# Splitting the projected keys in SBUF on GpSimd instead of in PSUM on ScalarE and VectorE, in a cross-attention and feed-forward kernel

## The chip, the cores and the metric

The kernel runs on one core of one Trainium2 chip. The metric is the device time of one execution in microseconds (us). Times of single instructions are given in us or nanoseconds (ns). The engines are TensorE (PE in the profile; PEld is its weight load), VectorE (DVE), ScalarE (ACT), GpSimd (POOL) and SyncE (SP, which here only issues DMAs).

## The reference

For each of 32 batches there are 56 query rows and 1500 context rows of width 128; attention has 16 heads of width 8. What is computed, cut to what matters:

```python
# _layernorm(x): over the last axis; ctx: [32, 1500, 128]; x: [32, 56, 128]
k = split_heads(ctx @ Wk + bk)
v = split_heads(ctx @ Wv + bv)
q = split_heads(_layernorm(x) @ Wq + bq)
scores = einsum('bhqd,bhkd->bhqk', q, k) / sqrt(8)
x = x + merge_heads(softmax(scores) @ v) @ Wo + bo
# only expert 1 of the 16 has a gate above rounding (its logit is 100)
x = x + relu(_layernorm(x) @ W1[1] + b1[1]) @ W2[1] + b2[1]
```

All inputs and the output are float32.

## The kernel before

The kernel is written engine by engine: each engine has its own program, and semaphores alone order them. The core of it is a pipeline over batches. A **step** works for one batch b on its scores, exponents and weighted sums of values, for b+1 on the maxima of its scores and its value projection, and for b+2 on the transposes and the key projection. There are 34 steps, numbered from -2 to 31; step -2 has only the work of b+2 and step -1 only that of b+1 and b+2. In a step the 1500 context rows are 12 tiles of 125, and three units of 500 for the keys. A step has four slots of six score products each (`SLOTS`, `SU`), and the maxima, transposes and projections stand at fixed places between these (`MX_PLACES`, `T_AT`, `K_AT`, `V_AT`). All engines follow the same order by hand.

**Keys.** A key unit is a float32 product of 500 columns on TensorE (`project_k`, L405 to L411), with one result bank for each unit. The scores use float32r operands, so that precision is kept by splitting: a key is the sum of a float32r value `k_hi` and a remainder `k_lo`. ScalarE reads the bank, adds the bias and writes `k_hi` (`store_k_hi`, L640, instruction at L645). VectorE then reads the same bank again and writes `k_lo` as bank plus bias minus `k_hi` (`store_k_lo`, L813, instruction at L816); the places of its three calls among the maxima are in `K_LO_AT`. Until `k_lo_stored` has counted the unit, TensorE can't use that bank again: that is what the waits on it in `transpose_ctx`, `project_k`, `project_v` and ahead of `turn_sums` are for.

**Packing.** SyncE copies both parts into `k_pack` by DMA: rows 0 to 31 and 32 to 63 hold `k_hi` of one group of four heads, rows 64 to 95 `k_lo`. There are four groups and two parts (units 0 and 1; unit 2), three DMAs for each group and part, so 12 for a part and 24 for a batch (L251), all in one queue and in this order. Behind the 24 of one batch SyncE issues the load of the next context (`load_ctx`, L234). From step 0 on the DMAs of a part wait for `k_pack_ready`, which GpSimd counts up; in steps -2 and -1 they wait for `k_lo_stored` itself.

**GpSimd** in a step copies `q_mx` to `q_pack` (L313), makes two masked products `q_diag` from the split queries (L318), issues 12 DMAs that spread `q_diag` into `q_mx` (L332), and then waits, for each part, on `k_lo_stored` and on the scores that still read the old `k_pack`, and counts up `k_pack_ready` (L335 to L340).

**Maxima.** 24 products of 500 columns per step (`score_max`, L432) go through three banks; VectorE takes the maximum of each (`reduce_max`, L793), and a product waits for the reduction three before it. Group g of `k_pack` is first read by maximum number 2g. Then VectorE makes the shift from the maxima in six short instructions (`split_shift`, L796 to L811), TensorE spreads it (L440), and the scores of the next step can begin.

Of the kernel before, what the change touches and what calls it, by code (L numbers as in the profile page):

```python
# [19 lines left out]
F32 = mybir.dt.float32  # L20
F32R = mybir.dt.float32r
BF16 = mybir.dt.bfloat16
ALU = mybir.AluOpType
# [19 lines left out]
def xattn_ffn_kernel(nc, x, ctx, Wk, bk, Wv, bv, Wq, bq, Wo, bo, W1, b1, W2, b2, out):  # L43
# [42 lines left out]
                 (1, 1, 1, 1, 0, 0, 0, 0, 0))  # L86
    MX_FIRST = [sum(sum(c) for c in MX_COUNTS[:s]) for s in range(SLOTS + 1)]
    assert MX_FIRST[-1] == MX
    K_LO_AT = {(1, 5): 0, (2, 0): 1, (2, 5): 2}
    O_AT = {0: 0, 1: 1, 2: 2}  # L90
    PARTS = ((0, 2), (2, UN))

    with ExitStack() as es:
# [6 lines left out]

        ctx_rows = sb("ctx_rows", [KP, 2, KT, D])
        ctx_t = sb("ctx_t", [D, 2, SK])
        k_hi = sb("k_hi", [D, SK], F32R)
        k_lo = sb("k_lo", [D, SK], F32R)
        k_pack = sb("k_pack", [128, 2, G, SK], F32R)
# [61 lines left out]
        rows_spread, rows_stored, row_added = sem("rows_spread"), sem("rows_stored"), sem("row_added")  # L167
        ctx_loaded = [sem("ctx_loaded0"), sem("ctx_loaded1")]
        ctx_transposed, ctxt_stored = sem("ctx_transposed"), sem("ctxt_stored")
        k_projected, k_hi_stored, k_lo_stored = sem("k_projected"), sem("k_hi_stored"), sem("k_lo_stored")  # L170
        gate = sem("gate")
        q_diag_made, q_copied, k_pack_ready = sem("q_diag_made"), sem("q_copied"), sem("k_pack_ready")
        q_packed = [sem(f"q_packed{g}") for g in range(G)]
# [45 lines left out]
        @block.sync  # L219
        def _(sp):  # L220
            sp.dma_start(x_sb[:], x_dram).then_inc(x_loaded, 16)
            for dst, src in ((wq_sb, Wq), (bq_sb, col(bq)), (wk_sb, Wk), (bk_sb, col(bk))):
                sp.dma_start(dst[:], src).then_inc(qk_loaded, 16)

            def load_rest():
                for dst, src in ((wv_sb, Wv), (wo_sb, Wo), (w1_sb, W1[EXPERT]), (bv_sb, col(bv)),
                                 (bo_row, row(bo)), (b2_row, row(b2[EXPERT]))):
                    sp.dma_start(dst[:], src).then_inc(w_loaded, 16)
                sp.dma_start(w2_sb[:], W2[EXPERT].rearrange("(h p) o -> p h o", p=128)).then_inc(w_loaded, 16)
                for h in range(2):  # L230
                    sp.dma_start(b1_sb[:, h:h + 1], col(b1[EXPERT, 128 * h:128 * h + 128])).then_inc(w_loaded, 16)

            def load_ctx(b):
                sp.dma_start(ctx_rows[:, b.par], ctx_dram[b.n]).then_inc(ctx_loaded[b.par], 16)  # L234

            def step(b):
                b2_, b3_ = b.plus(2), b.plus(3)
                if inside(b, 3) and inside(b, 1):
                    sp.wait_ge(ctx_transposed, UN * (b.n + 2))
                    load_ctx(b3_)  # L240
                if not inside(b, 2):
                    return
                for part, (lo, hi) in enumerate(PARTS):
                    cols = slice(UC * lo, UC * hi)
                    if inside(b):
                        sp.wait_ge(k_pack_ready, len(PARTS) * b2_.n + part + 1)
                    else:
                        sp.wait_ge(k_lo_stored, UN * b2_.n + hi)
                    for g in range(G):
                        for term, k in enumerate((k_hi, k_hi, k_lo)):  # L250
                            sp.dma_start(k_pack[R * term:R * term + R, b2_.par, g, cols].bitcast(F32),  # L251
                                         k[R * g:R * g + R, cols].bitcast(F32)).then_inc(k_packed[part][g], 16)

            load_ctx(Batch(0, 0))
            load_ctx(Batch(0, 1))
            load_rest()
            steps(sp, step, 4)
            for n in range(len(TB)):
                lo, hi = TB[n]
                sp.wait_ge(y_stored, n + 1)  # L260
                sp.dma_start(out_dram[:, lo:hi], xn[:, lo:hi]).then_inc(out_stored, 16)
            sp.wait_ge(out_stored, 16 * len(TB))

        @block.gpsimd
        def _(pool):
# [35 lines left out]
            pool.wait_ge(mask_made, 1)  # L301
            pool.wait_ge(q_lo_stored, 1)

            def step(b):
                b1_, b2_ = b.plus(1), b.plus(2)
                if inside(b, 1):

                    for g in range(G):
                        pool.wait_ge(q_packed[g], 16 * PACKS * (b1_.n + 1))
                    if inside(b, -1):  # L310
                        pool.wait_ge(scored, 2 * KT * b.n)
                    pool.sem_inc(gate, 1)
                    nc.gpsimd.tensor_copy(q_pack[0:3 * R, b1_.par], q_mx[:, b1_.par].bitcast(F32)).then_inc(q_copied, 1)  # L313
                if not inside(b, 2):
                    return

                for part, q in enumerate((q_hi, q_lo)):
                    nc.gpsimd.tensor_tensor(  # L318
                        q_diag[:, part],
                        q[:, bass.ds(b2_.n, 1), :].bitcast(F32).broadcast_to([D, HG, SQ]),  # L320
                        head_mask[:].rearrange("p (i o) -> p i o", o=1).broadcast_to([D, HG, SQ]),
                        ALU.mult).then_inc(q_diag_made, 1)

                pool.wait_ge(q_diag_made, 2 * (b2_.n + 1))
                if inside(b):
                    pool.wait_ge(max_scored, MX * (b.n + 1))
                    pool.wait_ge(q_copied, b.n + 1)
                pool.sem_inc(gate, 1)

                for g in range(G):  # L330
                    for term, part in enumerate((0, 1, 0)):
                        pool.dma_start(q_mx[R * term:R * term + R, b2_.par, g].bitcast(F32),  # L332
                                       q_diag[R * g:R * g + R, part].rearrange("p i q -> p (i q)").bitcast(F32)
                                       ).then_inc(q_packed[g], 16)
                for _, hi in PARTS:  # L335

                    pool.wait_ge(k_lo_stored, UN * b2_.n + hi)
                    if inside(b):
                        pool.wait_ge(scored, 2 * KT * b.n + 2 * UT * hi)
                    pool.sem_inc(k_pack_ready, 1)  # L340
# [4 lines left out]
        def _(pe):  # L345
# [42 lines left out]
            def transpose_ctx(b, b2_, u):  # L388
                bank = T_UNIT[u]
                if u == 0:  # L390
                    pe.wait_ge(ctx_loaded[b2_.par], 16 * (b2_.k + 1))
                    if inside(b):
                        pe.wait_ge(v_stored, UN * (b.n + 1))
                    elif inside(b, 1):
                        pe.wait_ge(k_lo_stored, UN * b2_.n)
                elif u == 1 and inside(b, -2):
                    pe.wait_ge(attn_stored, b.n - 1)
                elif u == 2:
                    pe.wait_ge(ctxt_stored, UN * b2_.n + 1)
# [5 lines left out]
            def project_k(b, b2_, u):  # L405
                if u < 2:
                    pe.wait_ge(ctxt_stored, UN * b2_.n + u + 2)
                else:
                    pe.wait_ge(k_lo_stored, UN * b2_.n + 1)
                mm(ps[:, K_UNIT[u], 0:UC], wk_sb[:], ctx_t[:, b2_.par, UC * u:UC * u + UC],  # L410
                   start=True, stop=True).then_inc(k_projected, 1)  # L411

            def project_v(b, b1_, u):
                if u:
                    pe.wait_ge(v_stored, UN * b1_.n + u)
                elif inside(b, 2):
                    pe.wait_ge(k_lo_stored, UN * (b.n + 2) + 2)
                for s in range(UT):
                    t = UT * u + s
                    last = mm(ps[0:KP, V_UNIT[u], D * s:D * s + D], ctx_t[:, b1_.par, KP * t:KP * t + KP], wv_sb[:],  # L420
# [70 lines left out]
            def step(b):  # L491
# [19 lines left out]
                for slot in range(SLOTS):  # L511
                    for n in range(SU):
                        if n == 2:
                            maxima(slot, "sums")
                            if slot == LAST and inside(b, -1):
                                if inside(b, 2):
                                    pe.wait_ge(k_lo_stored, UN * (b2_.n + 1))
                                turn_sums(bm)
                            maxima(slot, "attend")

# [76 lines left out]
        def _(act):  # L597
# [39 lines left out]
                copy(ctx_t[:, b2_.par, UC * u:UC * u + UC],  # L637
                     ps[:, T_UNIT[u], 0:UC]).then_inc(ctxt_stored, 1)

            def store_k_hi(b, b2_, u):  # L640
                act.wait_ge(k_projected, UN * b2_.n + u + 1)
                if inside(b, 1) and u % 2 == 0:
                    for g in range(G):
                        act.wait_ge(k_packed[u // 2][g], 16 * PACKS * (b.n + 2))
                nc.scalar.activation(k_hi[:, UC * u:UC * u + UC], ps[:, K_UNIT[u], 0:UC],  # L645
                                     ACT.Identity, bias=bk_sb[:]).then_inc(k_hi_stored, 1)

            def step(b):
                b1_, b2_ = b.plus(1), b.plus(2)
                def stores(slot, when):  # L650
                    if inside(b, 2):
                        for u in T_AT.get((slot, when), ()):
                            store_ctx_t(b, b2_, u)
                        for u in K_AT.get((slot, when), ()):
                            store_k_hi(b, b2_, u)
                    if inside(b, 1):
                        for u in V_AT.get((slot, when), ()):
                            store_v(b, b1_, u)
# [57 lines left out]
        def _(dve):  # L716
# [93 lines left out]
                dve.wait_ge(shift_step, 5 * b1_.n + 5)  # L810
                vec.tensor_copy(shift[:, :, 2], rest2[:]).then_inc(shift_split, 1)  # L811

            def store_k_lo(b2_, u):  # L813
                dve.wait_ge(k_hi_stored, UN * b2_.n + u + 1)
                cols = slice(UC * u, UC * u + UC)
                vec.scalar_tensor_tensor(k_lo[:, cols], ps[:, K_UNIT[u], 0:UC], bk_sb[:],  # L816
                                         k_hi[:, cols].bitcast(F32), ALU.add, ALU.subtract).then_inc(k_lo_stored, 1)

            def step(b):
                bm, b1_, b2_ = b.plus(-1), b.plus(1), b.plus(2)  # L820
                for slot in range(SLOTS):
                    if slot == 0 and inside(b, -1):
                        store_acc(bm)
                    for n in range(MX_FIRST[slot], MX_FIRST[slot + 1]):
                        at = slot, n - MX_FIRST[slot]
                        if at in K_LO_AT and inside(b, 2):
                            store_k_lo(b2_, K_LO_AT[at])
                        if at == (LAST, sum(MX_COUNTS[LAST][:3])) and inside(b, -1):
                            invert_sums(bm)
                        if inside(b, 1):  # L830
# [76 lines left out]
```

## Time and profile before

| | before |
|---|---|
| median of 3 runs | 860.12 us (859.45 to 861.3) |
| profiled execution, first to last instruction (span) | 858.9 us |
| PE busy | 828.9 us (97%) |
| DVE busy | 682.5 us (79%) |
| ACT busy | 553.9 us (64%) |
| POOL busy | 267.3 us (31%) |
| granted TensorE clock, mean | 0.992 of full |
| chain that ended last | PE 94%, DVE 3%, DMA 1%, ACT 1% |

The profile holds one execution. Busy time is the time in which an engine runs instructions; idle time in front of an instruction is put down to the engine or DMA whose semaphore came last (its releaser). The ends of PE's instructions are modelled, so a busy PE may still be slower than its peak. The chain that ended last is followed back from the last instruction, at each step to what released it or to the instruction ahead of it on its engine. The span is 1.2 us shorter than the median of the runs; what is around it is not in the trace.

### The profile page before, as it was taken

The page shows a single profiled execution, that of the slowest core. Times are in us where ns is not written, and L with a number is a line of the kernel's source. Part 1 is how long each engine was busy: PE and PEld are TensorE (multiplying, and loading weights), DVE is VectorE, ACT ScalarE, POOL GpSimd, SP SyncE. Part 2 cuts the span into 40 slices and gives each one's busy share as a digit, 9 for nine tenths or more (in the row PEclk, how much of TensorE's full clock was granted, in tenths as well). Part 3 has the DMA queues.
Part 4 walks back from the last instruction along what each step waited for, and adds up shares of the span by engine and source line. Part 5 has one row for each costly group of instructions (what it writes and reads, how often), then busy time and mean ns, then how long its engine had stood idle before and what let it go on. Part 6 is the DMA issues. An engine that isn't in the chain of part 4 may idle for free.

```text
span 858.9 us, 29928 instructions
## 1 busy us (share of the span) xinstructions
PE 828.9 (97%) x10448; PEld 685.2 (80%) x10448; DVE 682.5 (79%) x1354; ACT 553.9 (64%) x1116; POOL 267.3 (31%) x506
## 2 busy tenths in 40 slices
PE   2889999999999999999999999999999999999998
PEld 1467888888888888888888888888888888888876
DVE  6677888787888888788888888888887878888855
ACT  1536666666766676767666767666667676766663
POOL 6632223333322233333222333332233333222000
PEclk9989999999999999999999999999999999999999
DMA  4565555455555544655555456555554555554101
GB/s 139 140 173 124 144 139 139 130 151 139 144 136 140 139 129 131 153 140 142 136 141 135 131 134 151 140 141 136 143 133 129 141 146 142 140 137 109 37 3 44
DMA packets 58719, 112.11 MB, mean 131 GB/s; under 512 B 19490, under 2 KB 42404, under 8 KB 58692
## 3 DMA queue, kind: packets, MB, share of 16 engines
q1 hardware_dynamic: 46404, 100.72, 45.7%
q0 software_dynamic: 12288, 11.03, 5.2%
q8 instruction: 17, 0.28, 0.1%
q14 instruction: 10, 0.08, 0.0%
HBM read 26.02 MB, written 0.92 MB: 31 GB/s over the span
## 4 chain that ended last, share of the span: by engine, by line
PE 94%; DVE 3%; DMA 1%; ACT 1%; issue 0%; POOL 0%; SPq 0%; POOLq 0%; ACTq 0%
PE ps L432 23%; PE ps L455 20%; PE ps L470 19%; PE ps L420 10%; PE ps L410 9%; PE ps L401 5%; PE ps L440 2%; PE ps L487 2%; DMA k_pack<-k_lo 1%; PE ps L479 1%; DVE mx L793 1%; PE ps L567 1%; PE ps L575 1%; DVE ident_bf L746 1%; PE ps L361 1%
## 5 line engine op out<-in xcount | busy, mean ns | idle before, releaser
L793 DVE TENSOR_REDUCE mx<-ps 112x1 f32<-112x500 f32 x768 | 475.0, 670 | 50.3 <-PE ps L432 44.4
L622 ACT ACTIVATE probs<-ps 125x448 f32<-125x448 f32 x768 | 378.8, 550 | 194.8 <-PE ps L455 193.9
L432 PE MATMUL ps<-k_pack,q_mx 96*112 96x500 f32 x768 | 357.5, 467 | 3.8 <-DVE mx L793 2.4
L455 PEld LDWEIGHTS ps<-q_pack,k_pack 128*125 128x125 f32 x1536 | 265.1, 189 | 47.7 <-ACT probs L622 24.4
L455 PE MATMUL ps<-q_pack,k_pack 128*125 128x224 f32 x1536 | 287.0, 279 | 1.7 <-ACT probs L622 1.7
L332 POOL DMA_DIRECT2D q_mx<-q_diag x384 | 189.8, 502 | 30.0 <-POOL q_diag L318 22.4
L313 POOL CAST q_pack<-q_mx 96x896 fp32r<-96x896 f32 x32 | 29.7, 927 | 490.8 <-PE ps L455 480.4
L432 PEld LDWEIGHTS ps<-k_pack,q_mx 96*112 96x112 f32 x768 | 136.3, 178 | 53.3 <-DVE mx L793 31.0
L470 PE MATMUL ps<-probs,v_ext 125*32 125x112 f32 (+1 forms) x6144 | 173.7, 261 | 0.0
L470 PEld LDWEIGHTS ps<-probs,v_ext 125*32 125x32 f32 (+1 forms) x6144 | 141.3, 104 | 26.6 <-issue 22.4
L420 PE MATMUL ps<-wv_sb,ctx_t 128*125 128x128 f32 x768 | 103.1, 277 | 0.0
L410 PE MATMUL ps<-ctx_t,wk_sb 128*128 128x500 f32 x192 | 97.2, 589 | 0.7 <-DVE k_lo L816 0.7
L420 PEld LDWEIGHTS ps<-wv_sb,ctx_t 128*125 128x125 f32 x768 | 91.5, 188 | 3.0
L645 ACT ACTIVATE k_hi<-ps,bk_sb 128x500 fp32r<-128x500 f32 x96 | 65.3, 680 | 38.1 <-PE ps L410 38.1
L816 DVE SCALAR_TENSOR_TENSOR k_lo<-ps,bk_sb,k_hi 128x500 fp32r<-128x500 f32 x96 | 70.5, 735 | 24.3 <-ACT k_hi L645 22.3
L631 ACT COPY v_ext<-ps 125x512 f32<-125x512 f32 x96 | 56.4, 587 | 27.9 <-PE ps L420 26.4
L637 ACT COPY ctx_t<-ps 128x500 f32<-128x500 f32 x96 | 53.4, 587 | 9.2 <-PE ps L401 5.7
L401 PE MATMUL ps<-ident,ctx_rows 125*128 125x125 f32 x384 | 54.8, 282 | 0.0
L401 PEld LDWEIGHTS ps<-ident,ctx_rows 125*128 125x128 f32 x384 | 46.6, 148 | 3.9 <-issue 1.5
L773 DVE COPY acc_sb<-ps 128x224 f32<-128x224 f32 x32 | 12.5, 392 | 41.8 <-PE ps L470 41.8
L410 PEld LDWEIGHTS ps<-ctx_t,wk_sb 128*128 128x128 f32 x192 | 32.1, 193 | 3.6 <-DVE k_lo L816 1.5
L835 DVE CAST q_pack<-ps 32x448 fp32r<-32x448 f32 x32 | 20.1, 629 | 16.7 <-PE ps L440 16.7
(81 smaller groups left out, 363.1 us busy)
## 6 DMA issues: line engine op xcount, KB each, us to landing
k_pack<-k_hi SPq DMA_DIRECT2D x256, 125.0 KB, 2.3
ctx_rows<-in_ctx_dram SPq DMA_DIRECT2D x32, 750.0 KB
k_pack<-k_lo SPq DMA_DIRECT2D x128, 125.0 KB, 2.3
k_pack<-k_hi SPq DMA_DIRECT2D x256, 62.5 KB, 2.0
q_mx<-q_diag POOLq DMA_DIRECT2D x384, 28.0 KB, 1.9
k_pack<-k_lo SPq DMA_DIRECT2D x128, 62.5 KB, 2.0
x_sb<-in_x_dram SPq DMA_DIRECT2D x1, 896.0 KB, 5.4
out_dram<-xn SPq DMA_DIRECT2D x3, 256.0 KB, 2.3
```

Source lines behind the costliest of these rows:

```text
L332: pool.dma_start(q_mx[R * term:R * term + R, b2_.par, g].bitcast(F32), q_diag[R * g:R * g + R, part].rearrange("p i q -> p (i q)").bitcast ...
L401: last = nc.tensor.transpose(ps[:, bank, KP * s:KP * s + KP], ctx_rows[:, b2_.par, UT * u + s], ident[0:KP, 0:KP])
L410: mm(ps[:, K_UNIT[u], 0:UC], wk_sb[:], ctx_t[:, b2_.par, UC * u:UC * u + UC], start=True, stop=True).then_inc(k_projected, 1)
L420: last = mm(ps[0:KP, V_UNIT[u], D * s:D * s + D], ctx_t[:, b1_.par, KP * t:KP * t + KP], wv_sb[:], start=True, stop=True)
L432: mm(ps[0:PC, X_BANK[n % len(X_BANK)], 0:UC], q_mx[:, b1_.par, p // 2, PC * (p % 2):PC * (p % 2) + PC], k_pack[0:3 * R, b1_.par, p // 2, U ...
L455: last = mm(ps[0:KP, S_BANK[half], GC * g:GC * g + GC], k_pack[:, b.par, 2 * half + g, KP * t:KP * t + KP], q_pack[:, b.par, 2 * half + g] ...
L470: last = mm(ps[R * j:R * j + hi - lo, O_BANK, PC * i:PC * i + PC], v_ext[:, b.par, t, j, lo:hi], probs[0:KP, 2 * (t % RING) + j // 2, GC * ...
L622: nc.scalar.activation(probs[0:KP, 2 * (t % RING) + half], ps[0:KP, S_BANK[half], 0:HALF], ACT.Exp, scale=SCALE).then_inc(exped, 1)
L631: copy(dst, src).then_inc(v_stored, 1)
L645: nc.scalar.activation(k_hi[:, UC * u:UC * u + UC], ps[:, K_UNIT[u], 0:UC], ACT.Identity, bias=bk_sb[:]).then_inc(k_hi_stored, 1)
L793: vec.tensor_reduce(mx[:, n % PAIRS, n // PAIRS:n // PAIRS + 1], ps[0:PC, X_BANK[n % len(X_BANK)], 0:UC], AX.X, ALU.max).then_inc(max_redu ...
L816: vec.scalar_tensor_tensor(k_lo[:, cols], ps[:, K_UNIT[u], 0:UC], bk_sb[:], k_hi[:, cols].bitcast(F32), ALU.add, ALU.subtract).then_inc(k_ ...
```

## The change

ScalarE evacuates the key bank once, in full float32, to a new SBUF tile `k_full`. GpSimd then makes `k_hi` (a copy that rounds to float32r) and `k_lo` (`k_full` minus `k_hi`) from SBUF. VectorE's three instructions per step are gone. The three units are split in GpSimd's program at the place where it waited for `k_lo_stored`, behind its 12 DMA issues; the wait for the old `k_pack` DMAs moves from ScalarE to GpSimd with the writing of `k_hi`. TensorE's waits for a free key bank are now on ScalarE's store.

```diff
-    K_LO_AT = {(1, 5): 0, (2, 0): 1, (2, 5): 2}
+        k_full = sb("k_full", [D, SK])
...
                     else:
-                        sp.wait_ge(k_lo_stored, UN * b2_.n + hi)
+                        sp.wait_ge(k_lo_made, UN * b2_.n + hi)
...
+            def split_keys(b, b2_, u):
+                cols = slice(UC * u, UC * u + UC)
+                pool.wait_ge(k_stored, UN * b2_.n + u + 1)
+                if inside(b, 1) and u % 2 == 0:
+                    for g in range(G):
+                        pool.wait_ge(k_packed[u // 2][g], 16 * PACKS * (b.n + 2))
+                pool.sem_inc(gate, 1)
+                nc.gpsimd.tensor_copy(k_hi[:, cols], k_full[:, cols]).then_inc(k_hi_made, 1)
+                pool.wait_ge(k_hi_made, UN * b2_.n + u + 1)
+                nc.gpsimd.tensor_tensor(k_lo[:, cols], k_full[:, cols], k_hi[:, cols].bitcast(F32),
+                                        ALU.subtract).then_inc(k_lo_made, 1)
...
-                for _, hi in PARTS:
-
-                    pool.wait_ge(k_lo_stored, UN * b2_.n + hi)
+                for lo, hi in PARTS:
+                    for u in range(lo, hi):
+                        split_keys(b, b2_, u)
+                    pool.wait_ge(k_lo_made, UN * b2_.n + hi)
                     if inside(b):
                         pool.wait_ge(scored, 2 * KT * b.n + 2 * UT * hi)
                     pool.sem_inc(k_pack_ready, 1)
...
                 else:
-                    pe.wait_ge(k_lo_stored, UN * b2_.n + 1)
+                    pe.wait_ge(k_stored, UN * b2_.n + 1)
                 mm(ps[:, K_UNIT[u], 0:UC], wk_sb[:], ctx_t[:, b2_.par, UC * u:UC * u + UC],
...
-            def store_k_hi(b, b2_, u):
+            def store_k(b, b2_, u):
                 act.wait_ge(k_projected, UN * b2_.n + u + 1)
-                if inside(b, 1) and u % 2 == 0:
-                    for g in range(G):
-                        act.wait_ge(k_packed[u // 2][g], 16 * PACKS * (b.n + 2))
-                nc.scalar.activation(k_hi[:, UC * u:UC * u + UC], ps[:, K_UNIT[u], 0:UC],
-                                     ACT.Identity, bias=bk_sb[:]).then_inc(k_hi_stored, 1)
+                if inside(b, 1):
+                    act.wait_ge(k_lo_made, UN * (b.n + 1) + u + 1)
+                nc.scalar.activation(k_full[:, UC * u:UC * u + UC], ps[:, K_UNIT[u], 0:UC],
+                                     ACT.Identity, bias=bk_sb[:]).then_inc(k_stored, 1)
...
-            def store_k_lo(b2_, u):
-                dve.wait_ge(k_hi_stored, UN * b2_.n + u + 1)
-                cols = slice(UC * u, UC * u + UC)
-                vec.scalar_tensor_tensor(k_lo[:, cols], ps[:, K_UNIT[u], 0:UC], bk_sb[:],
-                                         k_hi[:, cols].bitcast(F32), ALU.add, ALU.subtract).then_inc(k_lo_stored, 1)
...
-                        if at in K_LO_AT and inside(b, 2):
-                            store_k_lo(b2_, K_LO_AT[at])
```

The waits of TensorE in `transpose_ctx`, `project_v` and ahead of `turn_sums` change from `k_lo_stored` to `k_stored` in the same way, with the same counts.

## Rows read from the trace of the kernel before

**Rows 1.** Busy time by stretch: us and instruction counts per engine, PEclk, DMA share, GB/s.

```profile
110.00:210.00 100.00, 100.00 (x1300) 83.72 (x1298) 82.25 (x159) 68.16 (x140) 32.71 (x63) 1.00 0.55 141
```

**Rows 2.** Waits of PE's weight loads, 66 to 795 us: total us, times, longest.

```profile
PEld ps L432 <- DVE mx L793: 24.9, 121, 0.2
...
PEld ps L432 <- issue: 17.9, 88, 0.4
```

**Rows 3.** Timeline of one step, all engines: start, duration, engine, line, operation [idle before <-releaser].

```profile
402.84 5.93 POOL L332 DMA_DIRECT2D q_mx<-q_diag  x12 [0.71 <-POOL q_diag L318]
...
403.54 5.12 DVE L793 TENSOR_REDUCE mx<-ps 112x1 f32<-112x500 f32 x8
...
410.29 0.18 PEld L432 LDWEIGHTS ps<-k_pack,q_mx 96*112 96x112 f32 x1 [0.23 <-DVE mx L793]
...
412.65 0.69 ACT L645 ACTIVATE k_hi<-ps,bk_sb 128x500 fp32r<-128x500 f32 x1
...
416.24 1.15 SPq L251 DMA_DIRECT2D k_pack<-k_hi  x2
...
417.26 0.68 ACT L645 ACTIVATE k_hi<-ps,bk_sb 128x500 fp32r<-128x500 f32 x1 [0.45 <-PE ps L410]
...
421.79 0.42 DVE L779 TENSOR_TENSOR inv_mask<-inv_sum,block_mask 112x256 f32<-112x256 f32 x1
...
424.54 0.93 POOL L313 CAST q_pack<-q_mx 96x896 fp32r<-96x896 f32 x1 [15.78 <-PE ps L455]
```

**Rows 4.** The chain that ended last, in order of time: start, us, what.

```profile
5.03 5.20 DVE ident_bf L746
...
45.03 10.68 DMA k_pack<-k_lo
...
73.17 0.74 DVE k_lo L816
```

**Rows 5.** Timelines of POOL, SP and PE in steps -2 and -1.

```profile
23.17 6.07 POOL L332 DMA_DIRECT2D q_mx<-q_diag  x12 [0.67 <-POOL q_diag L318]
...
26.27 1.24 SPq L251 DMA_DIRECT2D k_pack<-k_hi  x2
...
41.83 0.48 SPq L234 DMA_DIRECT2D ctx_rows<-in_ctx_dram  x1
43.84 1.14 SPq L251 DMA_DIRECT2D k_pack<-k_hi  x2
...
37.24 0.94 PE L432 MATMUL ps<-k_pack,q_mx 96*112 96x500 f32 x3
...
39.39 1.00 PE L410 MATMUL ps<-ctx_t,wk_sb 128*128 128x500 f32 x2
```

**Rows 6.** Groups of instructions by line and shape: busy us, mean ns | idle before.

```profile
L816 DVE SCALAR_TENSOR_TENSOR k_lo<-ps,bk_sb,k_hi 128x500 fp32r<-128x500 f32 x96 | 70.5, 735 | 24.3 <-ACT k_hi L645 22.3
...
L313 POOL CAST q_pack<-q_mx 96x896 fp32r<-96x896 f32 x32 | 29.7, 927 | 490.8 <-PE ps L455 480.4 <-DVE k_lo L816 7.5 <-DMA q_mx<-q_diag 2.8
L318 POOL TENSOR_TENSOR q_diag<-q_hi,head_mask 128x224 fp32r<-128x224 f32 x32 | 17.7, 554 | 6.2 <-DVE q_lo L756 6.2
...
L297 POOL MEMSET k_pack<- 32x6000 f32 x2 | 10.2, 5135 | 0.1
...
L272 POOL MEMSET probs<- 128x448 f32 x1 | 0.5, 467 | 0.0
...
L293 POOL TENSOR_SCALAR_AFFINE_SELECT mask_parts<-mask_parts 128x16 f32<-128x16 f32 x1 | 0.2, 216 | 0.1
...
L270 POOL MEMSET eps<- 128x1 f32 x1 | 0.1, 99 | 0.0
```

**Rows 7.** Busy time by stretch at the start, columns as in the first group.

```profile
54.00:58.00 4.00, 3.61 (x17) 3.03 (x17) 1.26 (x2) 2.23 (x6) 2.75 (x6) 0.54 0.78 203
...
66.00:90.00 24.00, 23.55 (x314) 19.40 (x313) 18.44 (x35) 16.49 (x34) 7.89 (x15) 1.00 0.54 128
```

**Rows 8.** Issue to landing of the 12 k_pack DMAs issued from 26.27 to 34.2 us.

```profile
DMA to landing us min/median/max: 2.4/2.9/3.3
```

More of the change, by code:

```diff
@@ L169, in xattn_ffn_kernel @@
         ctx_transposed, ctxt_stored = sem("ctx_transposed"), sem("ctxt_stored")
-        k_projected, k_hi_stored, k_lo_stored = sem("k_projected"), sem("k_hi_stored"), sem("k_lo_stored")
+        k_projected, k_stored, k_hi_made, k_lo_made = (
+            sem(n) for n in ("k_projected", "k_stored", "k_hi_made", "k_lo_made"))
         gate = sem("gate")
@@ L394, in transpose_ctx @@
                     elif inside(b, 1):
-                        pe.wait_ge(k_lo_stored, UN * b2_.n)
+                        pe.wait_ge(k_stored, UN * b2_.n)
                 elif u == 1 and inside(b, -2):
@@ L416, in project_v @@
                 elif inside(b, 2):
-                    pe.wait_ge(k_lo_stored, UN * (b.n + 2) + 2)
+                    pe.wait_ge(k_stored, UN * (b.n + 2) + 2)
                 for s in range(UT):
@@ L516, in step @@
                                 if inside(b, 2):
-                                    pe.wait_ge(k_lo_stored, UN * (b2_.n + 1))
+                                    pe.wait_ge(k_stored, UN * (b2_.n + 1))
                                 turn_sums(bm)
@@ L654, in stores @@
                         for u in K_AT.get((slot, when), ()):
-                            store_k_hi(b, b2_, u)
+                            store_k(b, b2_, u)
                     if inside(b, 1):
@@ L811, in split_shift @@
                 vec.tensor_copy(shift[:, :, 2], rest2[:]).then_inc(shift_split, 1)
-            def store_k_lo(b2_, u):
-                dve.wait_ge(k_hi_stored, UN * b2_.n + u + 1)
-                cols = slice(UC * u, UC * u + UC)
-                vec.scalar_tensor_tensor(k_lo[:, cols], ps[:, K_UNIT[u], 0:UC], bk_sb[:],
-                                         k_hi[:, cols].bitcast(F32), ALU.add, ALU.subtract).then_inc(k_lo_stored, 1)
             def step(b):
-                bm, b1_, b2_ = b.plus(-1), b.plus(1), b.plus(2)
+                bm, b1_ = b.plus(-1), b.plus(1)
                 for slot in range(SLOTS):
```

## The prediction, made before the changed kernel ran

> **What bounds the kernel now.** I read the busy time by stretch first, then the waits of PE, then one step in the timeline, and last the chain through the first 90 us, where the picture differs. From step 1 on PE has no idle time: 100.00 of 100 us [rows 1], and the chain through a step consists of PE alone. The DVE work that the change takes away matters only if PE is waiting for DVE. The waits seem to say that it does: 24.9 us of weight loads of the maxima (L432) idle until DVE's reduction, 121 times, never over 0.2 us [rows 2]. But the same loads idle 88 times until nothing at all (17.9 us, "issue") [rows 2]. One instance shows that the label is empty: at 410.29 the load of maximum 10 is put down to DVE [rows 3]. It needs reduction 7, the last of the eight that began at 403.54 and ended at 408.66 [rows 3], 1.4 us before its 0.23 us of idle time began. The load followed a key product that kept the array busy. So in a step PE is the bound and DVE has room, with k_lo in it.
>
> In steps -2 to 0 it is different. There the first maxima of a batch wait for `k_pack`, and the chain has one DMA of 10.68 us, issued at 45.03, behind which PE begins batch 1's maxima [rows 4]. Before it SP issues 24 packing DMAs for batch 0 from 26.27 to 41.83, one context load, and batch 1's from 43.84 [rows 5].
>
> **The change part by part.**
>
> *Removed:* 96 DVE instructions of 735 ns, 70.5 us [rows 6]. In the steady steps their cover is PE, so I count nothing. In step 0 the chain goes through one of them (0.74 us at 73.17) [rows 4], and PE has 0.45 us of idle time between 66 and 90 [rows 7]; that is the most it can give back there: -0.45 us, once.
>
> *ScalarE's store* has the same shape and source bank: no change. Its new wait is for a split of the batch before, a whole step earlier. TensorE's bank waits end with ScalarE's store instead of DVE's, about 0.7 us earlier; with PE never idle in a step that is worth nothing.
>
> *Added on GpSimd:* per unit one copy of 128x500 and one two-input subtraction. Neither stands in the trace.
> - Copy: L313 takes 927 ns for 896 columns [rows 6]. The memsets of 448 columns and 1 column, 467 and 99 ns [rows 6], give 0.82 ns per column, so 927 - 396 x 0.82 = 0.60 us, which I take since L313 is the same kind of instruction. Bounds: in proportion, 0.52; no saving, 0.93.
> - Subtraction: L318 takes 554 ns for 224 columns [rows 6]. With 0.10 us fixed (the 1-column memset) the rest grows to 1.01, so 1.10 us, nearest to the only two-input row. Bounds: only the memset's slope on the added 276 columns, 0.78; in proportion, 1.24.
> - The wait between them: GpSimd's wait for its own result ahead of L293 idles it 0.1 us [rows 6]; ahead of the DMA issues 0.71 [rows 3]. I take 0.10; bounds 0 and 0.71.
>
> A unit is 1.80 us (1.30 to 2.88).
>
> *In a steady step* this lies beside other work. GpSimd is done with its DMA issues at 402.84 + 5.93 = 408.77 and next has work at 424.54 [rows 3]. ScalarE stores unit 1 by 413.34; unit 0, one unit of work earlier, is through by about 413.8, so unit 1 is split by 415.6, ahead of SP's issue at 416.24, which the scores set anyway [rows 3]. Were it late, at 2.88 a unit by about 0.6 us, the first consumer is the next step's first maximum, near 427.4. (A step is 24.4 us: the copy at 424.54, 0.93 us, two products of 0.55 and a wait of 0.71 put the next DMA issues at 427.28, after 402.84; the first reduction at 403.54 has a product of 0.5 ahead of it.) The group issued at 416.24 lands near 420.4, with three issues and the 2.9 us of [rows 8]. That slack is 7 us. Unit 2 is stored at 417.94 and split by 419.7, 4.8 us before GpSimd's next copy [rows 3]. So the steady cost is nothing.
>
> *In steps -2 and -1* nothing covers it, since the split stands behind the DMA issues in GpSimd's queue. For batch 0 these end at 23.17 + 6.07 = 29.24 [rows 5], whereas before, VectorE's `k_lo` let SP begin at 26.27. Two units more: 29.24 + 3.60, so SP begins at 32.9, +6.6 us.
> - SP's own queue: 24 issues in 41.83 - 26.27 = 15.56 us, then the context load of about 0.5 us: free for batch 1 at 49.0.
> - Through the maxima: the twelfth issue, group 3's `k_lo`, comes 11/24 of 15.56 = 7.1 us after the first, at 40.0, and lands 2.9 us later [rows 8], at 42.9. Maximum 6 needs it; before it ran at about 37.5, second of the three from 37.24 [rows 5]. Key unit 0 of batch 1 follows 1.9 us behind (39.39) [rows 5], so at 44.8; product 1.00, store 0.69, split 1.80: 48.3. Unit 1's store is done by then (a product 1.3 us later, 47.8), and its split ends at 50.1. GpSimd's own DMA issues for batch 1 end well before 44.8.
> - The later one holds: batch 1's packing begins at 50.1 instead of 43.84, +6.3. The context load stays about 3 us ahead of the critical DMA, so I keep its landing at 10.68 us, and PE begins batch 1's maxima +6.3 us later.
>
> From there on PE has no slack in which to make it up. Sum: +6.3 - 0.45 = +5.8 us. Against the span, 858.9 + 5.8 = 864.7; with the 1.2 us between span and median that the kernel before has, **866.0 us**. With 1.30 us a unit the same path gives +4.2 - 0.45 = +3.8 (863.9); with 2.88 it gives +10.6 - 0.45 = +10.1 (870.2).
>
> The clock is a smaller doubt. PE ran at 0.54 of full speed in 54 to 58 us [rows 7], between the levels 2.4 and 1.2 GHz, after idling behind the shift and for the DMA. It will now idle some 3 us longer at that place; 4 us more at the low level would cost about 2 us. I take nothing and keep it for the high end.
>
> **The rivals.**
>
> *A. The 10.68 us landing does not come back.* The 12 packing DMAs of [rows 8] took 2.4 to 3.3 us each, so without the crowd of that moment the packed keys would come in time, and the maxima of batch 0 become the bound. These start 5.4 us late at number 6, but DVE, which paces them, is rid of three instructions of 0.735 us: 5.4 - 2.2 - 0.45 = +2.8, so 862.9 us. For it: none of the twelve issued a few us earlier is near so long. Against it: the same context load goes ahead of it in the same queue.
>
> *B. DVE's relief reaches PE in the steady steps (faster).* Then the 24.9 us of [rows 2] are true waits of PE, and without k_lo they go: 866.0 - 24.9 = 841.1. It makes the kernel faster from the point where over 5.8 us, a quarter of them, are true. Against it: the instance at 410.29 and PE's 100.00 of 100 us.
>
> *C. GpSimd and VectorE lock each other out in every step (much slower).* VectorE's cast at 5.03 took 5.20 us [rows 4], to the end of the first of GpSimd's memsets of 5.1 us [rows 6]: one held the other up for a whole instruction. The split's last instruction would have to overlap VectorE's two-input work from 421.79 on (L779, then the shift) [rows 3], which ends just as PE needs it. Unit 2 starts at 417.94, so that needs over 3.8 us a unit; then a hit of 1.1 us in some 29 steps gives 866 + 32 = 898. At 1.80 us it is 2 us clear. The Trainium skill, "SBUF — State Buffer", section "Who interferes with whom", says that a VectorE instruction with two SBUF inputs contends with a GpSimd instruction that reads SBUF, and that the later one is fully blocked rather than slowed; by that rule reductions and copies out of PSUM are safe, and those are what VectorE does from 412 to 420. The trace agrees on the blocking with the 5.20 us.
>
> *D. The change relieves nothing PE waits for, and GpSimd's order costs nothing either.* That would be 860.1. Against it: 29.24 is later than 26.27 before any split has run.
>
> **How the numbers follow.** My forecast has 0.68, with its own range 863.9 to 870.2. A has 0.14, B 0.08, C 0.05, D 0.05. A measurement of this kernel tells about 0.2% (1.7 us) from no change, so "same" is 858.4 to 861.8: D, and the low edge of A (with 1.30 us a unit, +1.7). Faster is B, 0.08; same 0.07; slower 0.85. The range is 861.5 to 870.5: the forecast's bounds, stretched down through A; B, C and D lie outside it.
>
> **What would show each step.** Right: DVE busy about 612 us; POOL about 96 x 1.7 = 163 us more; SP's first packing DMA at 32 to 35 us and batch 1's at 48 to 54; step length unchanged, with PE at 100 of 100 in 110 to 210; the whole loss inside the first 70 us. Wrong: a shorter or longer steady step (B, C); batch 1's first `k_lo` landing within 4 us of its issue (A); SP beginning near 26 (D); a unit outside 1.3 to 2.9 us.

## The result, and the profile after

The changed kernel takes 866.15 us (median of 4 runs, 864.02 to 866.41) against 859.93 beside it: ratio 1.0064, 95% interval 1.0049 to 1.0079. It is slower, at the size forecast. The profiled execution took 866.06 us, its span is 864.2 us, 5.3 more than before.

First the steady steps. Busy time by stretch of the changed kernel (span, then busy us and instruction counts of PE, PEld, DVE, ACT, POOL, then granted clock, DMA share, GB/s):

```profile
58.00:66.00 8.00, 6.52 (x27) 5.85 (x27) 2.46 (x4) 3.74 (x8) 4.38 (x9) 0.50 0.87 204
...
110.00:210.00 100.00, 100.00 (x1306) 83.72 (x1309) 75.46 (x147) 68.23 (x139) 54.98 (x87) 1.00 0.55 140
...
110.00:800.00 690.00, 690.00 (x9026) 576.75 (x9026) 519.45 (x1010) 470.49 (x954) 376.33 (x589) 1.00 0.54 138
```

In 110 to 210 PE is at 100.00, as in [rows 1]; DVE fell from 82.25 to 75.46 there and POOL rose from 32.71 to 54.98, and PE took no notice of either. The waits of PE's weight loads from 66 to 795 us (total, times, longest) say the same:

```profile
PEld ps L446 <- DVE mx L806: 24.8, 120, 0.2
...
PEld ps L446 <- issue: 17.6, 88, 0.2
```

Before, these were 24.9 us, 121 times, and 17.9 us, 88 times [rows 2]. DVE lost three instructions a step and the idle time put down to it did not move by a measurable amount, while PE itself has no idle time in 110 to 800: these waits of the weight loads cost PE nothing, as the instance at 410.29 had said [rows 3].

The groups of the two new instructions and of the maxima's reduction in the changed kernel (busy us, mean ns | idle before, releaser):

```profile
L806 DVE TENSOR_REDUCE mx<-ps 112x1 f32<-112x500 f32 x768 | 478.8, 673 | 129.4 <-PE ps L446 120.9
...
L312 POOL CAST k_hi<-k_full 128x500 fp32r<-128x500 f32 x96 | 57.7, 601 | 173.4 <-ACT k_full L658 101.6
L314 POOL TENSOR_TENSOR k_lo<-k_full,k_hi 128x500 fp32r<-128x500 f32 x96 | 120.6, 1256 | 7.8
```

The copy is the forecast 0.60 us; the subtraction is 1.26 us, just over the upper bound of 1.24. DVE's reductions now idle 120.9 us for PE, where in the trace of before it is 44.4: DVE waits for PE, not PE for DVE.

The loss is at the start. The chain that ended last in the changed kernel, in order of time (start, us, what):

```profile
23.16 4.86 POOL q_mx L345 x10
...
29.23 0.61 POOL k_hi L312
29.93 1.24 POOL k_lo L314
...
31.79 1.25 POOL k_lo L314
33.06 0.60 SPq L252
...
36.24 2.33 DMA k_pack<-k_lo
...
43.22 1.27 DVE mx L806 x2
...
45.02 0.85 PE ps L424 x2
...
49.32 1.26 POOL k_lo L314
50.59 0.51 SPq L252
...
51.78 9.18 DMA k_pack<-k_lo
61.09 0.73 PE ps L446
```

Read it downwards: GpSimd's DMA issues, two splits behind them, SP at 33.06 in place of 26.27, batch 1's key product at 45.02, two more splits, SP at 50.59 in place of 43.84 [rows 5]. Then one long landing, 9.18 us where it was 10.68 [rows 4], and PE begins batch 1's maxima at 61.09. One link is not the forecast's: the chain comes to the key product at 45.02 from the sixth packing DMA of batch 0, issued at 36.24 and landed at 38.57, through PE's own work and two reductions of DVE. The twelfth landed near 42.75 (42.9 in the forecast), just as PE came to maximum 6, and no idle time of PE is put down to it.

Three places on PE fix the account. The same rows of PE's timeline, before and after (start, duration): the first maximum of batch 1, then the first context product (exponents times values; L470, now L484), which marks PE's pace from there on, and the one that stands at 81.43 before the change.

```profile
55.84 0.73 PE L432 MATMUL ps<-k_pack,q_mx 96*112 96x500 f32 x1 [0.39 <-DMA k_pack<-k_lo]
...
62.86 1.36 PE L470 MATMUL ps<-probs,v_ext 125*32 125x112 f32 x48
...
81.43 1.36 PE L470 MATMUL ps<-probs,v_ext 125*32 125x112 f32 x48
```

```profile
61.09 0.73 PE L446 MATMUL ps<-k_pack,q_mx 96*112 96x500 f32 x1 [1.48 <-DMA k_pack<-k_lo]
...
68.71 1.36 PE L484 MATMUL ps<-probs,v_ext 125*32 125x112 f32 x48
...
86.89 1.36 PE L484 MATMUL ps<-probs,v_ext 125*32 125x112 f32 x48
```

PE is 5.25 us late at the first, 5.85 at the second, and 5.46 at the third (86.89 for 81.43); the span ends 5.3 later. So +5.25 for the late packing, +0.60 in a stretch in which the granted clock is 0.50 (58 to 66 in the first fence; before, 0.54 in 54 to 58 [rows 7]), -0.39 in step 0, and -0.2 to the end. The medians differ by more, 6.2 us: the traced execution of the kernel before lay above their median (an execution with the same span of 858.9 us took 860.88).

### The profile page after: what moved, and what is told of

It reads as the page before. It is cut to its first block, busy times and chain, and to the rows that moved or that the text cites. A ratio compares the mean times of both kernels' runs of the same rounds, so it can differ in the third digit from the quotient of the medians.

```text
span 864.2 us, 30087 instructions
## 1 busy us (share of the span) xinstructions
PE 830.1 (96%) x10448; PEld 684.3 (79%) x10448; DVE 626.6 (73%) x1258; ACT 556.0 (64%) x1116; POOL 443.9 (51%) x698
## 4 chain that ended last, share of the span: by engine, by line
PE 92%; DVE 2%; POOL 2%; DMA 1%; ACT 1%; issue 1%; SPq 0%; POOLq 0%; DVEq 0%; ACTq 0%
PE ps L446 23%; PE ps L469 20%; PE ps L484 19%; PE ps L434 10%; PE ps L424 9%; PE ps L415 5%; PE ps L454 2%; PE ps L501 2%; DMA k_pack<-k_lo 1%; PE ps L493 1%; PE ps L581 1%; PE ps L589 1%; POOL q_mx L345 1%; DVE ident_bf L759 1%; DVE xn L749 1%
## 5 line engine op out<-in xcount | busy, mean ns | idle before, releaser
L806 DVE TENSOR_REDUCE mx<-ps 112x1 f32<-112x500 f32 x768 | 478.8, 673 | 129.4 <-PE ps L446 120.9
L484 PE MATMUL ps<-probs,v_ext 125*32 125x112 f32 (+1 forms) x6144 | 173.7, 261 | 0.0
L484 PEld LDWEIGHTS ps<-probs,v_ext 125*32 125x32 f32 (+1 forms) x6144 | 141.3, 104 | 26.7 <-issue 22.4
L312 POOL CAST k_hi<-k_full 128x500 fp32r<-128x500 f32 x96 | 57.7, 601 | 173.4 <-ACT k_full L658 101.6
L314 POOL TENSOR_TENSOR k_lo<-k_full,k_hi 128x500 fp32r<-128x500 f32 x96 | 120.6, 1256 | 7.8
L658 ACT ACTIVATE k_full<-ps,bk_sb 128x500 f32<-128x500 f32 x96 | 65.1, 678 | 38.4 <-PE ps L424 38.4
## 6 DMA issues: line engine op xcount, KB each, us to landing
k_pack<-k_hi SPq DMA_DIRECT2D x256, 62.5 KB, 2.0
k_pack<-k_lo SPq DMA_DIRECT2D x128, 62.5 KB, 2.1
```

Source lines behind the costliest of these rows:

```text
L312: nc.gpsimd.tensor_copy(k_hi[:, cols], k_full[:, cols]).then_inc(k_hi_made, 1)
L314: nc.gpsimd.tensor_tensor(k_lo[:, cols], k_full[:, cols], k_hi[:, cols].bitcast(F32), ALU.subtract).then_inc(k_lo_made, 1)
L484: last = mm(ps[R * j:R * j + hi - lo, O_BANK, PC * i:PC * i + PC], v_ext[:, b.par, t, j, lo:hi], probs[0:KP, 2 * (t % RING) + j // 2, GC * ...
L658: nc.scalar.activation(k_full[:, UC * u:UC * u + UC], ps[:, K_UNIT[u], 0:UC], ACT.Identity, bias=bk_sb[:]).then_inc(k_stored, 1)
L806: vec.tensor_reduce(mx[:, n % PAIRS, n // PAIRS:n // PAIRS + 1], ps[0:PC, X_BANK[n % len(X_BANK)], 0:UC], AX.X, ALU.max).then_inc(max_redu ...
```

## The experiments

My theory after this: all of the loss, and nothing else, arises in steps -2 and -1, where the split stands behind GpSimd's DMA issues; the steady steps are unmoved since PE is the bound. Rivals: part of the loss, or a hidden gain, in the steady steps; or a landing that is long by itself and decides alone. Each time below is given against the kernel before, run beside it.

**1. Step -2 as before the change, GpSimd from step -1 on.** ScalarE stores `k_hi` and VectorE subtracts out of PSUM for batch 0 alone.

```diff
-                    for u in range(lo, hi):
-                        split_keys(b, b2_, u)
+                    if inside(b, 1):
+                        for u in range(lo, hi):
+                            split_keys(b, b2_, u)
...
+                if not inside(b, 1) and inside(b, 2):
+                    for u in range(UN):
+                        store_k_lo(b.plus(2), u)
...
```

> Only step -2 is as before: ScalarE writes k_hi from PSUM and VectorE k_lo; from step -1 on GpSimd splits. Theory (the loss is the late start of the packing behind GpSimd's DMA issues in steps -2 and -1): SP packs batch 0 from 26.3 us, batch 1 from about 44.9 (GpSimd's DMA issues end near 40.7, two splits of 1.9 us behind the store at 41.1), PE begins batch 1's maxima at 55.6 to 56.5 us, total 859 to 861. Rival (the loss is spread over the steady steps, 31 x 0.17 us): 866 as in the changed kernel.

Measured 856.67 us against 859.71 (ratio 0.9958, 0.9942 to 0.9973), span 855.9: faster than both kernels, about 9 us under the changed one, and faster than the 859 to 861 expected. PE's timeline of this kernel (the shift of batch 0, batch 1's first maximum, the first context product):

```profile
51.28 0.83 PE L455 MATMUL ps<-ident_bf,shift 112*32 112x112 bf16 x8 [2.22 <-DVE shift L826]
...
55.11 0.45 PE L447 MATMUL ps<-k_pack,q_mx 96*112 96x500 f32 x1 [0.18 <-DMA q_mx<-q_diag]
...
60.87 1.36 PE L485 MATMUL ps<-probs,v_ext 125*32 125x112 f32 x48
```

With SP starting at 26.53 the 5.25 us are gone, and 2 us more: the first context product is at 60.87, before the change at 62.86. The shift of batch 0 is spread at 51.28, before at 52.90, because VectorE has no `k_lo` between the maxima of step -1. Of the 2 us, 0.73 show at batch 1's first maximum (55.11 for 55.84). The other 1.26 lie between the two rows, which are 5.76 us apart here and 7.02 before: the granted clock is 0.90 in 54 to 58 and 1.00 in 58 to 62 here, 0.54 and 0.61 before. PE did not wait for `k_pack` here; how much the relief is worth without the clock is not shown. In the changed kernel the relief is there too (maximum 6 of batch 0 is some 5.3 us late there, the shift only 3.65, 56.55 for 52.90), but hidden behind the wait for `k_pack`. The prediction had counted it only for rival A.

**2. Steps -2 and -1 both as before, GpSimd from step 0 on.** This takes away VectorE's relief in step -1 and keeps all later ones.

```diff
-                    if inside(b, 1):
+                    if inside(b):
                         for u in range(lo, hi):
                             split_keys(b, b2_, u)
...
+                        if at in K_LO_AT and inside(b, 2) and not inside(b):
+                            store_k_lo(b.plus(2), K_LO_AT[at])
...
```

> Steps -2 and -1 both as before the change (ScalarE's k_hi and VectorE's k_lo out of PSUM); GpSimd splits from step 0 on. Theory: the version with only step -2 as before gained 3.0 us of span because VectorE, relieved of three two-input subtractions in step -1, ended batch 0's maxima at 49.40 in place of 51.36. Without that relief batch 0's maxima end near 51.3 again, and only step 0's relief is left, about 0.4 us: 859.0 to 859.9 us. Rival: the gain came from step 0 and later, and stays: 856 to 857.5 us.

Measured 859.27 us against 859.52 (0.9991, 0.9981 to 1.0001), as expected. So the first experiment's gain comes from step -1, and 30 steps split by GpSimd are worth nothing that can be measured.

**3. Two units split ahead of the DMA issues** in steps -2 and -1, everything else as in the change.

```diff
+                early = 0 if inside(b) else 2
+                for u in range(early):
+                    split_keys(b, b2_, u)
...
-                    for u in range(lo, hi):
+                    for u in range(max(lo, early), hi):
                         split_keys(b, b2_, u)
```

> GpSimd still splits everything, but in steps -2 and -1 units 0 and 1 are split ahead of the 12 DMA issues; nothing else differs. Theory: SP packs batch 0 from 28.3 us (store of unit 0 at 24.5 and two splits of 1.9 us) and batch 1 from 45 to 46; total 860.5 to 862. Rival (the cost is the split itself in these steps, wherever it stands): 865 or more. Rival (steady steps): 866.

Measured 863.20 us (1.0032, 1.0021 to 1.0044): half the loss is back, less than expected. The chain shows where the rest stayed:

```profile
28.61 0.60 SPq L252
...
31.80 3.64 DMA k_pack<-k_lo
...
47.45 0.51 SPq L252
...
48.64 10.71 DMA k_pack<-k_lo
...
59.48 0.73 PE ps L450
```

SP starts 4.45 us earlier than in the changed kernel (28.61), but batch 0's landing is 1.3 us longer (3.64 for 2.33), and batch 1's 1.5 longer (10.71 for 9.18), so PE gains only 1.6 us at batch 1's first maximum. The place in GpSimd's queue is the cause of the late start; why both landings are longer, this run does not show.

**4. The long landing: the context load ahead of it.** The forecast kept 10.68 us because the same 750 KB load stands ahead in the same queue. Four kernels move that load. In the changed kernel, for batch 2, it goes into step -2, ahead of batch 0's packing:

```diff
-                if inside(b, 3) and inside(b, 1):
+                if isinstance(b.n, int) and b.n == -2:
+                    sp.wait_ge(ctx_transposed, UN)
+                    load_ctx(Batch(1, 0))
+                elif inside(b, 3) and inside(b, 1) and inside(b):
```

> The changed kernel with one edit: the context load for batch 2 is issued in step -2, ahead of batch 0's packing, instead of between the packings of batches 0 and 1. Theory (the long landing of batch 1's first k_lo is the context load ahead of it in the queue): landing 2.3 to 3.5 us in place of 9.2, PE begins batch 1's maxima at 59.6 to 60 (then right behind the scores) instead of 61.1, total about 864.8. Rival (the landing is long for another reason, such as GpSimd's own DMAs or the packing's own traffic): landing 8 to 10 us, total 866.

Measured 861.87 us (1.0014, 1.0001 to 1.0026), 4.3 us under the changed kernel and more than expected. Issue to landing of batch 1's packing, first in the changed kernel, then in this one (KB each, median us to landing), and this one's busy time from 58 to 66:

```profile
k_pack<-k_hi SPq DMA_DIRECT2D x6, 125.0 KB, 3.5
k_pack<-k_lo SPq DMA_DIRECT2D x3, 125.0 KB, 7.8
```

```profile
k_pack<-k_hi SPq DMA_DIRECT2D x7, 125.0 KB, 2.4
k_pack<-k_lo SPq DMA_DIRECT2D x3, 125.0 KB, 2.3
```

```profile
58.00:66.00 8.00, 7.79 (x91) 6.95 (x90) 5.06 (x8) 5.75 (x12) 4.30 (x9) 0.89 0.65 171
```

and PE's timeline (first maximum of batch 1, first context product):

```profile
59.92 0.38 PE L449 MATMUL ps<-k_pack,q_mx 96*112 96x500 f32 x1
...
64.89 1.36 PE L487 MATMUL ps<-probs,v_ext 125*32 125x112 f32 x48
```

The landing is short, and PE begins batch 1's maxima at 59.92 right behind its scores; that is 1.2 us earlier than in the changed kernel, as rival A's mechanism has it. The other 2.6 us of the 3.8 at the context product (64.89 for 68.71) lie between the two rows: 5.0 us from first maximum to context product here, at a clock of 0.89 in 58 to 66, and 7.6 in the changed kernel at 0.50, the 1.2 GHz level. PE stood 2.22 us for the shift in both kernels; in the changed one it then stood another 1.48 us for the DMA, and its clock stayed low until 67, here only until 60. The kernel before spent 7.0 us there too, which is why only 0.60 shows in the comparison.

The same edit in the kernel before the change:

> The kernel before with the context load for batch 2 issued in step -2 ahead of batch 0's packing, and nothing else. Theory: the long landing goes, but PE waited only 0.39 us for it in the kernel before, so 859.5, 0.1 to 0.5 us less. Rival (the landing holds the whole chain): 852.

Measured 866.37 us against 861.19 (1.0059, 1.0035 to 1.0082): slower, where a little faster was expected. Here batch 0's packing follows the load by 3.4 us (22.11 to 25.54), not by 10.6, and it is now this packing that lands late. Its issues from 24 to 35 us:

```profile
k_pack<-k_hi SPq DMA_DIRECT2D x8, 125.0 KB, 4.1
k_pack<-k_lo SPq DMA_DIRECT2D x4, 125.0 KB, 8.7
```

Before, the second figure is 3.0 there, and 10.0 at batch 1; in this kernel batch 1's is 2.4. PE waits 5.1 us for batch 0's keys. (The trace is of the shortest of its runs, 862.82, so it shows the mechanism and not the whole price.)

And the same edit on top of experiment 1:

> Both edits together: step -2 as before the change, and the context load for batch 2 ahead of batch 0's packing. Theory: packing of batch 1 from 44.9 us lands within 3 us, so that the maxima and shift of batch 0 set the time, which VectorE does about 2 us faster without k_lo; PE begins batch 1's maxima near 53.5, total 857 to 858, below the kernel before. Rival (landing stays long): 860.

Measured 860.97 us (1.0017, 1.0003 to 1.0030), missed for the same reason: `k_lo` of batch 0 lands 9.1 us (median) after its issue, and PE waits 5.3 us for it.

Last, experiment 1 with the load between the two parts of batch 0's packing, so that all three distances stand in one trace:

```diff
-                if inside(b, 3) and inside(b, 1):
+                if inside(b, 3) and inside(b, 1) and inside(b):
...
+                    if part and not inside(b, 1):
+                        sp.wait_ge(ctx_transposed, UN)
+                        load_ctx(Batch(1, 0))
```

> Step -2 as before the change, GpSimd from step -1, and the ctx load of batch 2 issued between the two parts of batch 0's packing, near 34 us, in place of 41.8. Theory (the packing that follows the 750 KB load lands late): batch 1's k_lo packing, some 11 us behind the load, lands within 4 us of its issue in place of 8.5; batch 0's second part, right behind the load, lands about 9 us after its issue, near 43 to 44 us. TensorE reaches batch 1's maxima no earlier than its scores allow, near 54.9, so the total is 856 to 858 us. Rival (that landing is long whatever load stands ahead): 8 to 9 us for batch 1's k_lo, and 856.7 us; the landing tells them apart, not the time.

Measured 861.19 us (1.0015, 1.0003 to 1.0027). Its issues ahead of the load, from 24 to 33 us; right behind it (at 33.74), from 34 to 42; and from 44 to 52; then the chain that ended last, where the second of them holds PE up:

```profile
k_pack<-k_lo SPq DMA_DIRECT2D x3, 125.0 KB, 3.1
...
k_pack<-k_lo SPq DMA_DIRECT2D x4, 62.5 KB, 9.8
...
k_pack<-k_lo SPq DMA_DIRECT2D x3, 125.0 KB, 3.4
```

```profile
35.45 11.81 DMA k_pack<-k_lo
47.31 1.18 PE ps L450 x2
```

The landings came as the theory said: 3.1 ahead of the load, 9.8 right behind it, 3.4 some 11 us behind it. The time did not: the part behind the load landed at 47.3 and not at 43 to 44, and PE stood 4.4 us for it. A late landing is set by the load ahead and not by the batch, and a load that is moved hands it to the packing that comes a few microseconds behind. Where the next packing came 10.6 us behind (the first of these four kernels), it landed in 2.3 to 2.4 us.

Two more readings of these traces. From the load's issue to the landing of the first `k_lo` behind it, 12.7 to 14.3 us pass in seven of them (10.9 in that of experiment 2), although that `k_lo` was issued anywhere from 1.7 to 4.8 us (5.3) behind the load. And the delay is not one of SP's queue alone: of GpSimd's `q_mx` copies, which go through another queue, the latest of the next twelve behind the load takes 6.7 to 8.8 us in the same seven traces, and 1.8 to 3.4 in the twelves that have no load shortly ahead. How the load delays both is not shown.

**5. The steady steps.** In the kernel before, `k_lo` is cut to one column from step 0 on, so VectorE is relieved and GpSimd has nothing added.

```diff
-                cols = slice(UC * u, UC * u + UC)
-                vec.scalar_tensor_tensor(k_lo[:, cols], ps[:, K_UNIT[u], 0:UC], bk_sb[:],
+                n_cols = 1 if inside(b) else UC
+                cols = slice(UC * u, UC * u + n_cols)
+                vec.scalar_tensor_tensor(k_lo[:, cols], ps[:, K_UNIT[u], 0:n_cols], bk_sb[:],
...
```

> The kernel before, with VectorE's k_lo instruction cut to one column from step 0 on (the remainder of the later batches is left out), so VectorE is relieved and GpSimd gets nothing. Theory (PE never waits for VectorE in a steady step): 859.4, that is 0.4 us less at most, all of it in step 0. Rival (the 24.9 us of PE's waits put down to VectorE are true): 835 to 853.

Measured 860.75 us against 861.19 (0.9993, 0.9969 to 1.0017), and in its trace:

```profile
110.00:800.00 690.00, 690.00 (x9025) 576.07 (x9027) 532.44 (x1095) 468.47 (x954) 215.62 (x411) 1.00 0.54 138
```

DVE is down by 35 us here (567.56 before) and PE stays at 690.00 of 690: rival B falls.

Then the split done twice, and three times, in every step from 0 on (the extra ones into tiles that nothing reads):

```diff
+                if inside(b):
+                    for e in range(1):
...
+                        nc.gpsimd.tensor_copy(spare_hi[:], k_full[:, cols]).then_inc(spare, 1)
...
+                        nc.gpsimd.tensor_tensor(spare_lo[:], k_full[:, cols], spare_hi[:].bitcast(F32),
+                                                ALU.subtract).then_inc(spare, 1)
```

> From step 0 on every unit is split twice, the first time into spare tiles, so a unit takes 3.75 us on GpSimd; steps -2 and -1 as in the changed kernel. Theory (steady steps have some 2 us of room ahead of VectorE's two-input work, over 4 us ahead of GpSimd's next copy, and 7 us for the packing): unit 2 ends at the edge of the room, so 866 to 868 (0 to 0.1 us a step). Rival (GpSimd's work already sits on the path in steady steps): 1.9 us or more a step, 925 or more. Rival (lock between the engines at its full price of about 1 us a step): 895.

Measured 936.84 us (1.0891, 1.0853 to 1.0928), where I had expected next to nothing. One step's end in the timeline, POOL and DVE, and then PE's waits from 110 to 800 (total, times, longest):

```profile
431.04 1.25 POOL L323 TENSOR_TENSOR spare_lo<-k_full,spare_hi 128x500 fp32r<-128x500 f32 x1
431.22 1.36 DVE L805 TENSOR_TENSOR inv_mask<-inv_sum,block_mask 112x256 f32<-112x256 f32 x1
...
433.11 1.26 POOL L327 TENSOR_TENSOR k_lo<-k_full,k_hi 128x500 fp32r<-128x500 f32 x1
433.50 0.91 DVE L829 CAST shift<-neg_max 112x8 bf16<-112x8 f32 x1
```

```profile
PE ps L467 <- DVE shift L837: 41.4, 26, 2.2
```

VectorE's `inv_mask` takes 1.36 us where it has 0.42 alone, the cast of the shift 0.91 where it has 0.18, and each ends just behind GpSimd's subtraction. Over all steps the mean of `inv_mask` is 1.18 us (0.43 in the changed kernel), that of the first cast of the shift 0.89 (0.19), and that of its third cast 0.73 (0.19). PE then waits for the shift, 41.4 us in 26 waits, and for nothing else in this stretch; so it is the lock, though the time lies in the range of the rival with GpSimd's own work on the path. Over 30 steps the loss is (935.0 - 864.2)/30 = 2.4 us a step. The Trainium skill, "SBUF — State Buffer", § "Who interferes with whom", says that where VectorE and GpSimd contend for their shared port pair, as they can in a VectorE instruction with two SBUF inputs or a cast, the one that issues later is fully blocked; these rows agree.

With the split three times:

> As the run with two splits, with three: 5.6 us a unit. GpSimd's work per step is then 0.9 + 1.1 + 0.7 + 5.9 + 16.8 = 25.5 us against a step of 24.6, so GpSimd becomes the bound or blocks VectorE's shift: theory 1 to 4 us a step, 895 to 990. Rival (GpSimd never reaches PE): 866 to 868.

Measured 982.06 us (1.1402, 1.1359 to 1.1444), as expected: now GpSimd's queue is the bound in part, and PE waits 38.2 us in 75 waits for `k_pack` beside 25.8 us for the shift.

How near the changed kernel comes to this is in its own steady step (POOL, SP and DVE):

```profile
416.89 0.60 POOL L312 CAST k_hi<-k_full 128x500 fp32r<-128x500 f32 x1 [2.98 <-ACT k_full L658]
...
418.78 0.59 POOL L312 CAST k_hi<-k_full 128x500 fp32r<-128x500 f32 x1
419.45 1.25 POOL L314 TENSOR_TENSOR k_lo<-k_full,k_hi 128x500 fp32r<-128x500 f32 x1
...
421.20 1.15 SPq L252 DMA_DIRECT2D k_pack<-k_hi  x2
...
423.86 1.27 POOL L314 TENSOR_TENSOR k_lo<-k_full,k_hi 128x500 fp32r<-128x500 f32 x1
...
426.44 0.42 DVE L792 TENSOR_TENSOR inv_mask<-inv_sum,block_mask 112x256 f32<-112x256 f32 x1
```

Units 0 and 1 are split by 420.70, 0.5 us ahead of SP's issue; unit 2 ends at 425.13, 1.3 us ahead of `inv_mask`. Nothing meets here, and the mean of `inv_mask` over all 32 steps is 425 ns before and after the change.

## Why the prediction was right, and where it was not

- *PE bounds the steady steps, DVE has room*: right, shown by the cut `k_lo` and by the second experiment.
- *A unit of 1.80 us*: a little too cheap. The copy held (0.601 for 0.60). The subtraction was mis-sized, 1.256 us for 1.10 and outside its bounds of 0.78 to 1.24: scaling the masked product with a fixed part of 0.10 was too kind, even the plain proportion fell 0.02 short. From start to start a unit takes 1.89 us (416.89 to 418.78). POOL rose by 176.6 us (443.9 for 267.3), for a forecast 163; DVE came to 626.6, for about 612.
- *Steps -2 and -1*: the times came nearly as worked out: SP at 33.06 for 32.9, batch 1's key product at 45.02 for 44.8, its packing at 50.59 for 50.1. Most of the half microsecond is the dearer subtraction. One link was another: the forecast let the twelfth packing DMA hold maximum 6, the chain runs through the sixth, PE's work and DVE's reductions. That both lead to the same time is luck.
- *The landing kept at 10.68*: mis-sized, 9.18. The reason given (the context load ahead) is what the moved loads show; that its length would stay was only assumed. So at batch 1's first maximum PE came 5.25 us late (6.75 at SP, less 1.50), not 6.3.
- *The clock as nothing*: 0.60 us were lost against the kernel before where the granted clock was 0.50; it had been kept only for the high end.
- *Step 0's relief*: 0.39 for 0.45.
- *From span to time*: 864.7 was forecast and 864.2 came; the profiled run lies 1.9 us above its span, where I added 1.2. The 1.2 set the span of one execution against the median of others; one execution of the kernel before gives 2.0 (span 858.9, time 860.88). These two errors cancel in 866.0. In the +5.8 itself the dearer path (+0.45) and the clock (+0.60) stand against a shorter landing (-1.50). So the size is right in its main term, and its closeness is in part luck.
- *Rival A* did not occur: the landing was 9.18 us. It becomes short when the load is moved out of the way, and then the time is 861.87, near its 862.9; but 2.6 us of that gain lie where the clock differs, which its sum left out. *Rival B* fell. *Rival D* fell at SP's start.
- *Rival C* did not occur, but two of its terms failed. The limit of 3.8 us a unit looked at unit 2 alone, which also queues behind units 0 and 1: from 416.89, three units must end by 426.44, so the limit is about 3.2 us (an estimate from those rows), and at 3.78 us a unit, split twice, the lock was there. A hit costs 2.4 us a step and not 1.1, since it strikes up to three instructions, whose means rise by 2.0 us together. Of the 2.4, PE's waits hold 1.6 (41.4/26); the granted clock was also lower (0.98 in 110 to 800, for 1.00), and how the rest divides is not shown. The clear distance is 1.3 us, not 2.
- *Not counted in the forecast*: VectorE's relief in step -1, about 0.33% by the first two experiments, with the clock that went with it. It was hidden behind the wait for `k_pack`, so its absence did no harm to the sum, but it is what makes the version of experiment 1 faster than both.

What stays open: why the landing is 9.18 us in one order, 10.7 in another, both some 3.5 us behind the load, and 5.6 in the trace of experiment 2, 5.3 us behind it; and whether the `k_hi` DMAs of a group are late too. The three DMAs of a group count up one semaphore, so the trace's landing is sure only for the last, which is `k_lo`.

## What to carry to other kernels

Work that is moved to an engine which also issues DMAs waits for all that stands ahead in its queue; look for it first in the prologue, where no steady work covers it, and keep the old engine there if it is free. Count a relief even where another wait hides it: once that wait goes, the relief is what decides. Before a load is moved, see which transfers will follow it within a few microseconds.

## What the runs showed of the hardware that I had not expected

- Behind a 750 KB load from HBM the first SBUF-to-SBUF `k_lo` copy, issued 1.7 to 5.3 us later in the same queue, landed in 5.6 to 11.8 us, for 62.5 as well as 125 KB; without the load ahead `k_lo` copies took 2.0 to 3.6. Copies in GpSimd's queue were late at the same time (the latest 6.7 to 8.8 us). A packing that began 10.6 us behind the load landed in 2.3 to 2.4 us, one that began 11.1 us behind in 3.4.
- One 1.26 us subtraction on GpSimd held up an instruction of 0.18 us on VectorE to 0.91; several in the chain of short instructions ahead of PE were hit in a step.
- Behind one wait of 2.22 us PE's granted clock was 0.50 for 3 to 4 us (experiment 1 and the first of the moved loads); where a second wait of 1.48 us followed (the changed kernel), for some 10 us. The same products took 7.6 us there and 5.0 with the load moved.
